# Attention in a decoder layer: the order of the value products and the projection in a step, and one mask product for two diagonals

### What is the reference?

```python
qkv = x @ Wqkv.T + bqkv
q, k, v = jnp.split(qkv, 3, axis=-1)
q, k, v = (to_heads(q), to_heads(k), to_heads(v))     # 16 heads of 32
q = _rope(q)
k = _rope(k)
att = jnp.einsum('bhqd,bhkd->bhqk', q, k) * scale
causal = jnp.tril(jnp.ones((t, t), dtype=bool))
att = jnp.where(causal, att, -jnp.inf)
att = jax.nn.softmax(att, axis=-1)
y = jnp.einsum('bhqk,bhkd->bhqd', att, v)
y = y.transpose(0, 2, 1, 3).reshape(b, t, c)
y = y @ Wo.T + bo
...
x = x + _L0_attn_ref(_layernorm(x, axis=-1), ...)
```

### What does the change do?

Two things are changed, both in TensorE's program. In a step of the attention, the value products are issued ahead of the general work instead of behind it. And for units of two heads on 256 keys, the two masks of 128 columns, each issued after its head's scores, become one product that writes both diagonal blocks after the scores of both heads, with `start` only on the first score product.

```diff
                 for j, r in enumerate(heads):
                     ins = pe.matmul(out[:, j * nk:(j + 1) * nk], q_stack[b.parity][0:96, place(g, r), qt * P:(qt + 1) * P],
-                                    k_stack[b.parity][0:96, place(g, r), 0:nk], start=not masked, stop=masked and j == nh - 1)
-                    if not masked:
-                        ins = pe.matmul(out[:, (j + 1) * nk - P:(j + 1) * nk], ident_b[:], mask_b[:], start=False, stop=True)
+                                    k_stack[b.parity][0:96, place(g, r), 0:nk], start=not masked and j == 0, stop=masked and j == nh - 1)
+                if not masked:
+                    ins = pe.matmul(view(out[:], nk - P, [[nk, nh], [1, P]]), ident_b[:], view(mask_b[:], 0, [[0, nh], [1, P]]),
+                                    start=False, stop=True)
                 ins.then_inc(scores_done, 1)
...
                     now = group_at(s, 5, b2, b3)
                     if now:
                         turn_inv(*now)
-                    general(s, b0, b1, b3)
                     if s < 3 and b3:
                         values(b3, s + 9)
                     if s >= 3 and b2:
                         values(b2, s - 3)
+                    general(s, b0, b1, b3)
```

### Where does the old version spend its time?

How to read it: one execution, slowest core, us unless ns; L and a number is a source line. 1 busy time by engine, 2 the same in 40 slices (tenths; PEclk the granted TensorE clock), 3 DMA queues, 4 the chain that set the end, 5 groups by cost and what they waited for, 6 DMA issues and landing times.

```text
span 2602.0 us, 42737 instructions
## 1 busy us (share of the span) xinstructions
PE 2503.8 (96%) x14856; PEld 2127.0 (82%) x14856; DVE 1130.7 (43%) x1977; ACT 1134.4 (44%) x2836; POOL 726.3 (28%) x675
## 2 busy tenths in 40 slices
PE   6999999999969999997999999999999999999998
PEld 6788888888758999986888888888888888888887
DVE  5666666666549899884212211221222112211221
ACT  3676766666756667664322222222222222222222
POOL 3435353535328788870000000000830000000000
PEclk8999999999979999997999999999999999999999
DMA  6676667676624555545401110111321101100100
GB/s 145 98 119 101 118 97 121 95 122 94 108 72 146 161 170 173 167 148 170 162 8 65 65 48 17 65 65 45 102 96 65 34 32 65 65 31 34 65 17 17
DMA packets 129940, 233.65 MB, mean 90 GB/s; under 512 B 12312, under 2 KB 20792, under 8 KB 129824
## 3 DMA queue, kind: packets, MB, share of 16 engines
q1 hardware_dynamic: 125104, 223.12, 35.9%
q0 software_dynamic: 2560, 8.39, 1.0%
q10 hardware_dynamic: 2160, 0.53, 0.1%
HBM read 131.18 MB, written 50.50 MB: 70 GB/s over the span
## 4 chain that ended last, share of the span: by engine, by line
PE 54%; DVE 0%; DMA 0%; SPq 0%; issue 0%; ACT 0%; DVEq 0%
PE moe_bank L760 18%; PE moe_bank L761 18%; PE moe_bank L762 18%; DMA w_stage<-in_w 0%; DVE w_lo L1389 0%; SPq L1260 0%; DVE x_rows L1420 0%; SPq L1248 0%; ACT w_hi L1319 0%; DVE tile_sum L1352 0%; PE moe_bank L1432 0%; SPq L1256 0%; DVE logit_sums L1349 0%; DVE numbers L1346 0%; DVE chosen L1358 0%
## 5 line engine op out<-in xcount | busy, mean ns | idle before, releaser
L1403 DVE TENSOR_TENSOR h_lo<-hid,h_hi 128x512 fp32r<-128x512 f32 x256 | 182.8, 714 | 1075.4 <-ACT h_hi L1337 1075.4
L1333 ACT ACTIVATE hid<-moe_bank,b_cols 128x512 f32<-128x512 f32 x256 | 176.6, 690 | 1021.5 <-PE moe_bank L762 1021.4
L760 PE MATMUL moe_bank<-z_hi,w_hi 128*128 128x512 f32 x1024 | 399.7, 390 | 2.9 <-DVE w_lo L1389 2.9
L761 PE MATMUL moe_bank<-z_lo,w_hi 128*128 128x512 f32 x1024 | 399.4, 390 | 0.0
L762 PE MATMUL moe_bank<-z_hi,w_lo 128*128 128x512 f32 x1024 | 399.3, 390 | 0.0
L760 PE MATMUL moe_bank<-w_hi,h_hi 128*128 128x512 f32 x1024 | 398.3, 389 | 0.0
L761 PE MATMUL moe_bank<-w_lo,h_hi 128*128 128x512 f32 x1024 | 398.3, 389 | 0.0
L762 PE MATMUL moe_bank<-w_hi,h_lo 128*128 128x512 f32 x1024 | 398.3, 389 | 0.0
L760 PEld LDWEIGHTS moe_bank<-z_hi,w_hi 128*128 128x128 f32 x1024 | 192.9, 188 | 43.1 <-issue 3.0
L761 PEld LDWEIGHTS moe_bank<-z_lo,w_hi 128*128 128x128 f32 x1024 | 193.1, 189 | 40.1
L762 PEld LDWEIGHTS moe_bank<-z_hi,w_lo 128*128 128x128 f32 x1024 | 192.8, 188 | 40.0
(11 more groups left out here) (180 smaller groups left out, 4735.2 us busy)
## 6 DMA issues: line engine op xcount, KB each, us to landing
q_stack<-r_hi SPq DMA_DIRECT2D x64, 256.0 KB, 5.6
k_stack<-r_hi SPq DMA_DIRECT2D x64, 256.0 KB, 7.5
z_hi<-zT_d SPq DMA_DIRECT2D x16, 1024.0 KB, 7.7
z_lo<-zT_d SPq DMA_DIRECT2D x16, 1024.0 KB, 9.8
x_rows<-x_d SPq DMA_DIRECT2D x16, 1024.0 KB, 8.6
x_in<-in_x SPq DMA_DIRECT2D x16, 512.0 KB, 3.8
q_stack<-r_lo SPq DMA_DIRECT2D x32, 256.0 KB, 7.0
k_stack<-r_lo SPq DMA_DIRECT2D x32, 256.0 KB, 8.7
```

What stands on the lines that cost most here:

```text
L760: pe.matmul(out, lhs[0], rhs[0], start=first, stop=False)
L761: pe.matmul(out, lhs[0], rhs[1], start=False, stop=False)
L1333: act.activation(hid[:, j % 2, :], h_bank[j % 4][:], ACT.Gelu_apprx_tanh, bias=b1_cols[:, e, j:j + 1]).then_inc(h_bank_free, 1)
L1403: dve.tensor_tensor(h_lo[:, j % 2, :], hid[:, j % 2, :], h_hi[:, j % 2, :].bitcast(F32), ALU.subtract).then_inc(h_low, 1)
```

### How fast was the old version?

| | |
|---|---|
| time, median of 3 runs | 2603.62 us (2599.36 to 2605.42) |
| the profiled execution: its own time / its span | 2603.65 us / 2602.0 us |
| TensorE busy in the span | 2503.8 us (96%) |
| VectorE / ScalarE / GpSimd busy | 43% / 44% / 28% |
| TensorE, VectorE, ScalarE, GpSimd busy in the 490 us from 110 to 600 us (attention) | 490.0 / 323.3 / 338.7 / 221.2 us |
| granted TensorE clock in that stretch | 1.00 |

### What did the forecast say?

TensorE was taken to set the attention's pace; a 1.5 to 1.9 us wait less 0.7 us saved, about +0.9 us in 14 rounds, less 1.4 us in two, gave +10 us: 2612 us, between 2590 and 2626.

### What happened to the run time?

New time over old: 1.0096, so slower.

The changed kernel took 2629.64 us, median of four runs (2629.2 to 2630.18), against 2604.52 us before (2599.36 to 2607.34): a ratio of 1.0096, 95% interval 1.0083 to 1.0109. It is slower by 25 us. The profiled execution has a span of 2627.5 us against 2602.0 us, 25.5 us more, at the same mean granted clock of 0.983.

A forecast was written before the change was run, and what follows sets the result against it.

The forecast's parts named there:

- That step 9 waits: Value products opening a new group of heads in step 9 wait for VectorE's normalising, 1.5 to 1.9 us a round.
- The path that was read: Ahead of step 9: VectorE normalises only after scaling x, which waits for GpSimd's Newton steps, and ends at 307.31 us.
- That half of the savings would stay: Only TensorE's savings behind the wait of step 9 remain, about half: 0.7 us a round.
- The savings of a whole round: One mask for both scores, 0.10 us in eight units, plus fp32r work side by side: roughly 1.4 us a round.
- Standing fp32r work (the split products of projections and scores) side by side: Projection and next scores, both fp32r, stand together on TensorE: some 0.08 us saved in about six steps a round.
- The rounds at the ends: Two of 16 rounds scale no new x and gain 1.4 us each; the 14 others lose about 0.9 us each.
- The predicted way to the other side: Earlier value products and scores pull the normalising forward; wait under 0.5 us, end near 2588 us; faster by over 0.2%: 0.24.

### Why the prediction had the direction right and the size wrong

**The main cause of the outcome.** The attention runs in rounds of twelve steps. In steps 6, 9 and 0 of a round the value products open a new group of heads in a bank that holds the group before, so they need VectorE to have normalised that group. Before, a projection (or output projection) of about 3 us on TensorE stood between the transposes of the probabilities and these products and covered the normalising. With the products moved up, TensorE waits for it three times a round: 0.72, 0.99 and 0.45 us. The changed kernel takes 2629.6 us against 2604.5. With TensorE's program as changed, and only VectorE's program reordered so that layer norm work and the split of x stand behind the normalising, the waits are gone but for 0.08 us in step 9, and it takes 2601.0 us (2606.1 for the kernel before in the same session).

**That step 9 waits: right, and its size held.** The prediction read that TensorE would be ready at 305.58 us and the normalising ends only at 307.31 us, that this end hangs on a latency of GpSimd and VectorE that TensorE can't shorten, and that 1.5 to 1.9 us of waiting a round follow. From the first transpose of step 3 to the end of that normalising it was 23.05 us before, 23.17 us after, 23.27 us with the new order alone. So the round is that latency, 0.15 us from its end to the start of the value products, and TensorE's work from the value products of step 9 to the transposes of the next step 3: 23.17 + 0.15 + 21.99 = 45.31 us, against 45.28 us measured (mean of 13 rounds). The waiting inside the latency is 0.99 us in step 9 and 0.72 us in step 6, together 1.71 us. The path that was read, GpSimd's Newton steps for the layer norm of a later sequence and then VectorE's scaling of that x, holds in ten of the 13 rounds: there the scaling starts within 0.1 us of the last Newton step's end, though VectorE's own queue comes free at about the same time. In the other three it starts 1.37 us after that end, behind earlier work in VectorE's queue.

**That half of the savings would stay: wrong; here the sum failed.** The prediction took 0.7 us saved behind the wait off each round, and came to +0.9 us; the round, by its median, grew by 45.24 - 43.72 = +1.52 us. TensorE's work from the value products of step 9 to the next step 3, the part behind the wait, was 19.05 us before; with the projection of 3.04 us now in it, it would be 22.09 us, and it measured 21.99. Of the 0.7 us only 0.1 us was left, for two reasons:

- Step 0 waits as well, 0.45 us (1.00 us from transposes to value products, 0.55 without a wait), and this lies behind the wait of step 9, so it counts in full. The prediction looked at one of the three places that wait for the normalising. In step 0 the low half of x (what its rounded copy leaves out), 0.68 us on VectorE, stands ahead of the normalising. This is most of what was missing: with VectorE's work moved and step 0 free of its wait, the part behind the wait took 21.54 us, 0.55 us less than the 22.09.
- The savings of a whole round were put at 1.4 us (the terms given, eight units at 0.10 us and six steps at 0.08 us, make 1.28), and 0.6 us were there. The merged mask alone shortened the round by 0.60 us (43.72 to 43.12), 0.08 us for each of the eight units of two heads. Standing fp32r work (the split products of projections and scores) side by side gave nothing, and no measurement stood behind its 0.08 us: with it, and the waits nearly gone, the round is 43.19 us. The scores behind a projection do start cheaper (0.36 us a unit, 0.46 behind an fp32 product), but the value products right behind the transposes start later by about as much: from the first transpose it is 0.53 us to them, where it was 0.36 us to the projection. Of these 0.6 us, 0.55 us and not half lay behind the wait; that without the wait of step 0 this would have come near the 0.7 us was luck.

**The wait of step 6 was missed, but hardly changes the sum.** It is 0.72 us, and lies ahead of that of step 9 inside the same latency: without it, TensorE would wait about that much longer in step 9. This is worked out, as no run removed the wait of step 6 alone. It counts once the wait of step 9 is removed: with the scaling of x moved behind the normalising in step 9, the round was 44.32 us, and with VectorE's work in steps 6 and 0 moved too, 43.19 us.

**The rounds at the ends: wrong, and half of the miss.** The prediction let 14 rounds lose 0.9 us each and two without a new x gain 1.4 us each, +10 us in all. Measured were +25.1 us. Thirteen full rounds lost 19.6 us, 8 us more than forecast for them. The start of the attention lost another 6.6 us and its end gave back 1.1 us, where the forecast had a gain of 1.9 us for both: 7 us more. At the start, the value products of step 9 wait 2.96 us in the first round with scores, and TensorE's work behind them takes 1.7 us longer than in a full round at a granted clock of 0.50 to 0.80. The predicted way to the other side, that the normalising is pulled forward by earlier value products, did not happen: the latency was 23.05 us before and 23.17 us after.

**What stays open.** Some 1.6 us of the start were lost before the first scores, where the change does nothing; the four other kernels of the experiments reach their first scores at 55.4 to 56.2 us, the kernel before at 55.5 and the changed one at 57.1, so this needn't belong to the change. Nor does any run show why the granted clock fell there, as it also fell with the merged mask alone, without such a wait. A second accumulator for the value products, so that a new group need not wait, was not tried: all eight banks are in use. The other half of the same bank would have VectorE read a bank that TensorE writes; by the Trainium skill, "PSUM — Partial Sum Buffer", section "PSUM bank collisions raise a hardware error", two engines in one bank and quadrant collide even at different addresses. No run here shows it.

### What carries over to other kernels?

Work that stands ahead of a consumer in an engine's queue can be the cover for another engine's latency: before it is moved, list every semaphore that the work behind it waits on, at every place where it does, and read from the trace when each is raised, not only whether the engine is busy throughout. Where the new order makes such a wait, look first at what stands ahead of the producer in its own queue; here moving work of VectorE, which is 63% busy in the attention, without touching the program of TensorE, gave back 28.6 us. And once a round is set by a latency, savings ahead of the wait are worth nothing until the latency is shortened: 0.60 us a round by the merged mask were worth 0.37 us beside the new order.

### What did the runs show of the hardware that was not expected?

- Standing fp32 beside fp32 and fp32r beside fp32r saved nothing: less its waits, the round of the kernel with only the new order is 43.70 us, that of the kernel before 43.72. What the first product of a kind costs depends on its neighbour (scores 0.36 or 0.46 us; value products 0.53 us behind transposes), and in steps 1, 2 and 5, which have no wait, the sum stayed (4.50, 4.73 and 4.73 us in both orders).
- From the recorded end of a VectorE operation to the start of the TensorE product that waited for it is 0.14 to 0.16 us, in 36 of 36 such waits. The Trainium skill, "Perfetto Trace Analysis", section "Per-instruction lifecycle: what the profiler-reported window actually captures", says that waiting for a semaphore and its propagation fall outside the recorded window; the trace agrees, with these 0.15 us. This constant told in step 6 that the value products waited for VectorE's normalising, where the trace names ScalarE's copy of the probabilities.
